# Conditional matrices followed by a low-rank adapter: the first two pairs of batches in a new order

## The diff under test

On SP the load of B (`b_raw`) and of the second half of B21 go out before the wait for the indices, and B12 before the condition matrices; the load of x of pair 2 waits for four sums of quarters in place of five. B11 is loaded in four parts in place of two. On PE ten matmuls on the identity stand ahead of everything; in pair 0 the last product, into `b_ps`, stands ahead of the low rank, and its first two finals move into the step of pair 1, behind the product with A; the two others move back by one product each. On ACT and DVE the lists of pairs 0 and 1 are reordered: the third part of B right behind the two others, `w_low(2)` ahead of the sums of z, T3 ahead of N4, the split of T3 ahead of N4's sum.

```diff
         wc_loaded = sem("wc_loaded")
         a_loaded = sem("a_loaded")
         b_sel_loaded = [sem(f"b_sel_loaded{j}") for j in range(2)]
-        b11_loaded = [sem(f"b11_loaded{h}") for h in range(2)]
+        b11_loaded = [sem(f"b11_loaded{k}") for k in range(KH)]
         b21_loaded = [sem(f"b21_loaded{h}") for h in range(2)]
         b12_loaded = sem("b12_loaded")
         b22_loaded = sem("b22_loaded")
...
             load_x0(2)
             load_x0(3)
             sp.dma_start(scal[:, :], scalings).then_inc(scal_loaded, 16)
+            sp.dma_start(b_raw, b_t).then_inc(b_loaded, 16)
             load_w(B21[:, 0:1024], KH, 2, 0, b21_loaded[0])
+            load_w(B21[:, 1024:2048], KH + 2, 2, 0, b21_loaded[1])
             sp.wait_ge(idx_loaded, 32)
             conds, adapters = picks(0)
             load_a(adapters)
-            load_w(B21[:, 1024:2048], KH + 2, 2, 0, b21_loaded[1])
-            sp.dma_start(b_raw, b_t).then_inc(b_loaded, 16)
             load_w(B22, KH, KH, HALF, b22_loaded)
+            load_w(B12, 0, KH, HALF, b12_loaded)
             load_wc(conds)
-            load_w(B12, 0, KH, HALF, b12_loaded)
 
             sp.wait_ge(x0_lo_ready, 4)
             sp.wait_ge(xa_done, 1)
...
             sp.wait_ge(out_act_ready, 1)
             store(0, Z11)
 
-            sp.wait_ge(t_ready, 5)
+            sp.wait_ge(t_ready, 4)
             load_x(2, 1)
             step(1, 0)
             with sp.Fori(1, NP // 2 - 1) as i:
...
                                           skip_group_check=True)
                 return mm
 
+            def warm_up():
+
+                pe.wait_ge(ident_ready, 1)
+                for _ in range(10):
+                    nc.tensor.matmul(xa_ps[:, 0:P], ident[:, :], ident[:, :], start=True, stop=True)
+
             def first_pair():
 
                 for k in range(KH):
...
                     mm = first_product(d_ps, 3, 5, k, True)
                 mm.then_inc(first_done, 1)
 
-                for k in range(KH):
-                    if k % 2 == 0:
-                        pe.wait_ge(w_lo_ready, 9 + k // 2)
-                    mm = first_product(d_ps, 1, 1, k, False)
-                mm.then_inc(first_done, 1)
+                for bank, block in ((d_ps, 1), (b_ps, 0)):
+                    for k in range(KH):
+                        if k % 2 == 0:
+                            pe.wait_ge(w_lo_ready, 9 + k // 2)
+                        mm = first_product(bank, block, 1, k, False)
+                    mm.then_inc(first_done, 1)
                 pe.wait_ge(xa_lo_ready, 2)
                 pe.wait_ge(b_sel_loaded[0], 64)
                 low_rank(c_ps, 0, 0).then_inc(lr11_done, 1)
                 pe.wait_ge(b_sel_loaded[1], 64)
+                low_rank(d_ps, 1, 0)
                 low_rank(a_ps[0], 1, 0)
-                low_rank(a_ps[0], 1, 1)
-                low_rank(d_ps, 1, 0).then_inc(lr1_done, 1)
-
-                for k in range(KH):
-                    mm = first_product(b_ps, 0, 1, k, False)
-                mm.then_inc(first_done, 1)
+                low_rank(a_ps[0], 1, 1).then_inc(lr1_done, 1)
                 low_rank(b_ps, 0, 1).then_inc(lr12_done, 1)
-                pe.wait_ge(wc_lo_ready, 1)
-                final(0, Z11)
-                final(0, Z22)
 
             def step(p, slot, nth, second=False):
 
...
 
                 if not second:
                     pe.wait_ge(z_lo_ready, 4 * p - 4)
-                product(0, final_z12)
+                product(0, None if second else final_z12)
 
                 pe.wait_ge(xa_lo_ready, 2 * p)
                 pe.wait_ge(x_loaded[slot], 16 * (nth + 1))
                 xa_product(p, slot)
+                if second:
+                    pe.wait_ge(wc_lo_ready, 1)
+                    final(0, Z11)
+                    final(0, Z22)
 
                 pe.wait_ge(z_sum_ready, 3 * p)
-                product(1, final_z21)
+                product(1, final_z12 if second else final_z21)
 
                 pe.wait_ge(m1_ready, p + 1)
-                product(2)
+                product(2, final_z21 if second else None)
 
                 product(3)
                 pe.wait_ge(xa_lo_ready, 2 * p + 2)
...
                 low_rank(a_bank, 1, 1).then_inc(lr1_done, 1)
                 product(6, final_z22)
 
+            warm_up()
             first_pair()
             step(1, 0, 0, second=True)
             with pe.Fori(1, NP // 2) as i:
...
                     act.wait_ge(final_done, 4 * p)
                 nc.scalar.copy(wc_hi[:, :, :], wc_raw[:, :, :]).then_inc(wc_hi_ready, 1)
 
-            for h in range(2):
-                act.dma_start(B11[:, 1024 * h:1024 * (h + 1)].rearrange("p (k o) -> p k o", k=2),
-                              w_t[2 * h * P:2 * (h + 1) * P, 0:HALF].rearrange("(k p) o -> p k o", p=P)
-                              ).then_inc(b11_loaded[h], 16)
+            for k in range(KH):
+                act.dma_start(B11[:, HALF * k:HALF * (k + 1)], w_t[k * P:(k + 1) * P, 0:HALF]
+                              ).then_inc(b11_loaded[k], 16)
 
 
             x0_high(0)
...
                 w_high(0, slice(512 * k, 512 * (k + 1)))
             x0_high(2)
             x0_high(3)
-            act.wait_ge(b21_loaded[0], 16)
-            w_high(3, slice(0, 1024))
+            for h in range(2):
+                act.wait_ge(b21_loaded[h], 16)
+                w_high(3, slice(1024 * h, 1024 * (h + 1)))
 
             act.wait_ge(first_done, 2)
             nc.scalar.copy(m5[:, :], a_ps[0][:, :]).then_inc(m5_ready, 1)
-            act.wait_ge(b21_loaded[1], 16)
-            w_high(3, slice(1024, 2048))
             xa_high(0)
             act.wait_ge(b_loaded, 16)
             act.wait_ge(scal_loaded, 16)
             b_high(0)
             b_high(1)
+            act.wait_ge(b_diff, 1)
+            b_high(2)
 
             nc.scalar.copy(m1[:, :], a_ps[1][:, :]).then_inc(m1_ready, 1)
             for h in range(2):
                 act.wait_ge(eye_added, 6 + 2 * h)
                 w_high(5, slice(1024 * h, 1024 * (h + 1)))
-            act.wait_ge(b_diff, 1)
-            b_high(2)
             nc.scalar.copy(u2[:, :], a_ps[1][:, :]).then_inc(u2_ready, 1)
             for h in range(2):
                 act.wait_ge(t_ready, h + 1)
...
             x_high(1, 1, 0, 0, second=True)
             act.wait_ge(t_ready, 3)
             w_high(2)
+            act.wait_ge(b_saved, 96)
+            x_high(2, 1, 0, 0, second=True)
             z_high(0, Z11, None, first=True)
             z_high(0, Z22, None, first=True)
-            act.wait_ge(b_saved, 96)
-            x_high(2, 1, 0, 0, second=True)
+
+            act.wait_ge(z_lo_ready, 1)
+            take_m1(1, a_ps[1])
             act.wait_ge(first_done, 3)
             x_high(3, 1, 0, 0, second=True)
+            xa_high(1)
             z_high(0, Z12, None, first=True)
             out_copy(0, Z11, first=True)
-
             z_high(0, Z21, a_ps[0], first=True)
             out_copy(0, Z22, first=True)
+            act.wait_ge(t_ready, 4)
+            w_high(4)
+            take_m5(1)
             act.wait_ge(first_done, 6)
             x_high(4, 1, 0, 0, second=True)
             x_high(5, 1, 0, 0, second=True)
+            wc_high(1)
+            take_u2(1, a_ps[1])
             x_high(6, 1, 0, 0, second=True)
-            take_m1(1, a_ps[1])
-            xa_high(1)
             act.wait_ge(t_ready, 5)
-            w_high(4)
-            take_m5(1)
-            wc_high(1)
-            act.wait_ge(t_ready, 4)
             w_high(6)
+            z_high(1, Z11, a_ps[1])
             x_high(0, 2, 1, 0)
-            take_u2(1, a_ps[1])
             x_high(1, 2, 1, 0)
+            z_high(1, Z22, a_ps[1])
             x_high(2, 2, 1, 0)
-            z_high(1, Z11, a_ps[1])
             x_high(3, 2, 1, 0)
-            z_high(1, Z22, a_ps[1])
-            x_high(4, 2, 1, 0)
             z_high(1, Z12, a_ps[1])
             out_copy(1, Z11)
+            x_high(4, 2, 1, 0)
             x_high(5, 2, 1, 0)
 
             def step(p, slot, nth, next_nth, last=False):
...
                 if not first:
                     dve.wait_ge(stored[c], 16 * p)
                 else:
-                    dve.wait_ge(t_ready, 4)
+                    dve.wait_ge(t_ready, 5)
                 nc.vector.tensor_copy(out_sb[c], out_ps[c % 2][:, :]).then_inc(out_dve_ready, 1)
 
 
...
             w_low(3, 5, slice(0, 1024))
             w_low(3, 6, slice(1024, 2048))
             xa_low(0)
-            b_low(0)
-            b_low(1)
+            for c in range(3):
+                b_low(c)
             w_low(5, 7, slice(0, 1024))
             w_low(5, 8, slice(1024, 2048))
-            b_low(2)
             dve.wait_ge(b12_loaded, 16)
             for h in range(2):
                 cols = slice(1024 * h, 1024 * (h + 1))
...
             right_sum(T2, B22, T1)
             x_low(0, 1, 0)
             x_low(1, 1, 0)
+            w_low(2, 11)
             z_sum(0, Z11, None, first=True)
```

(34 more changed lines are left out.)

## What the kernel has to compute

```python
w = weights[conditions]                         # 128 x 128 for each batch
x = x + jnp.einsum('bct,bcd->bdt', x, w)
H = jnp.einsum('btd,od->bto', x, W)             # W is 1024 x 1024
xa = jnp.einsum('btd,brd->btr', x, A[adapter_idx])
delta = jnp.einsum('btr,bor->bto', xa, Bm[adapter_idx])
x = x + H + delta * scalings[adapter_idx][:, None, None]
```

## The kernel as it stood

| what | value |
|---|---|
| time, median of 3 runs (lowest to highest) | 1565.05 us (1564.62 to 1567.57) |
| the profiled execution's own time, and its span | 1566.41 us, 1564.6 us |
| granted TensorE clock, mean | 0.997 |
| PE busy | 1540.6 us (98%) |
| DVE, ACT, POOL busy | 869.5 (56%), 629.1 (40%), 469.1 (30%) us |
| share of PE in the chain that ended last | 95% |

### Its profile

How to read it: one execution, slowest core, us unless ns; L and a number is a source line. 1 busy time by engine, 2 the same in 40 slices (tenths; PEclk the granted TensorE clock), 3 DMA queues, 4 the chain that set the end, 5 groups by cost and what they waited for, 6 DMA issues and landing times.

```text
span 1564.6 us, 28879 instructions
## 1 busy us (share of the span) xinstructions
PE 1540.6 (98%) x8461; PEld 1254.2 (80%) x8461; DVE 869.5 (56%) x1170; ACT 629.1 (40%) x1230; POOL 469.1 (30%) x459
## 2 busy tenths in 40 slices
PE   6899999999999999999999999999999999999998
PEld 4688888888888888888888888888888888888887
DVE  6856556555555555465565555554655655555543
ACT  5433434343444334343434443343434344433432
POOL 4322323223223223232233232232322332322320
PEclk9999999999999999999999999999999999999999
DMA  7444454454454444544544544445445445445442
GB/s 254 150 159 140 140 172 128 144 179 126 147 161 134 157 143 138 171 129 143 180 125 147 160 136 157 144 138 170 129 143 180 125 147 161 135 157 145 137 144 81
DMA packets 119280, 232.99 MB, mean 149 GB/s; under 512 B 17762, under 2 KB 50532, under 8 KB 119268
## 3 DMA queue, kind: packets, MB, share of 16 engines
q1 hardware_dynamic: 118724, 231.81, 47.7%
q10 hardware_dynamic: 544, 1.05, 0.2%
HBM read 164.10 MB, written 68.68 MB: 149 GB/s over the span
## 4 chain that ended last, share of the span: by engine, by line
PE 95%; issue 2%; POOL 1%; DMA 1%; SPq 0%; DVE 0%; ACT 0%; POOLq 0%; ACTq 0%
PE a_ps L302 43%; PE b_ps L302 23%; PE c_ps L302 11%; PE xa_ps L312 4%; PE out_ps L326 4%; PE out_ps L328 4%; PE out_ps L327 4%; PE a_ps L318 2%; PE b_ps L318 1%; PE c_ps L318 1%; DMA arena<-w_t_dram 1%; POOL x_sum L832 0%; DMA cond_sb<-cond_dram 0%; POOL wc_raw L848 0%; POOL x_sum L836 0%
## 5 line engine op out<-in xcount | busy, mean ns | idle before, releaser
L302 PE MATMUL a_ps<-w_parts,x_hi 128*128 128x512 f32 x2016 | 620.6, 389 | 0.0
L302 PEld LDWEIGHTS a_ps<-w_parts,x_hi 128*128 128x128 f32 x2016 | 378.4, 188 | 78.5
L302 PE MATMUL a_ps<-w_parts,x_lo 128*128 128x512 f32 x1008 | 392.1, 389 | 0.0
L302 PE MATMUL b_ps<-w_parts,x_hi 128*128 128x512 f32 x1008 | 319.1, 398 | 0.0
L682 DVE TENSOR_TENSOR x_lo<-x_sum,x_hi 128x512 fp32r<-128x512 f32 x252 | 224.1, 889 | 129.6 <-ACT x_hi L494 129.5
L302 PEld LDWEIGHTS b_ps<-w_parts,x_hi 128*128 128x128 f32 x1008 | 184.9, 188 | 47.8 <-issue 12.5
L302 PEld LDWEIGHTS a_ps<-w_parts,x_lo 128*128 128x128 f32 x1008 | 189.2, 188 | 39.3
L302 PE MATMUL b_ps<-w_parts,x_lo 128*128 128x512 f32 x504 | 196.3, 389 | 0.0
L508 ACT CAST z_parts<-m 128x512 fp32r<-128x512 f32 x128 | 79.6, 622 | 279.0 <-DVE m L699 279.0
L853 POOL TENSOR_TENSOR wc_lo<-wc_raw,wc_hi 128x256 fp32r<-128x256 f32 x64 | 48.2, 753 | 477.3 <-ACT wc_hi L539 477.3
L699 DVE TENSOR_TENSOR m<-c_ps,m 128x512 f32<-128x512 f32 x64 | 44.3, 692 | 214.9 <-PE c_ps L318 214.9
(11 more groups left out here) (80 smaller groups left out, 1934.6 us busy)
## 6 DMA issues: line engine op xcount, KB each, us to landing
b_sel<-b_scratch SPq DMA_DIRECT2D x512, 128.0 KB, 2.7
out_dram<-arena SPq DMA_DIRECT2D x256, 256.0 KB, 3.1
x_raw<-x_t_dram SPq DMA_DIRECT2D x32, 1024.0 KB, 5.4
arena<-x_t_dram SPq DMA_DIRECT2D x31, 1024.0 KB, 5.7
a_sel<-a_t_dram SPq DMA_DIRECT2D x128, 128.0 KB, 5.0
wc_raw<-cond_w_dram SPq DMA_DIRECT2D x128, 64.0 KB, 2.6
arena<-w_t_dram SPq DMA_DIRECT2D x2, 1024.0 KB, 9.0
arena<-w_t_dram ACTq DMA_DIRECT2D x2, 512.0 KB, 5.6
```

The lines of the kernel that those rows point to most:

```text
L302: mm = nc.tensor.matmul(bank[:, :], lhs[s][:, t], w_parts[s][:, v, k, :], start=OPENS[s] and k == 0 and v == 0 and lhs is x_hi, stop=k == ...
```

## Forecast, written ahead of the run

PE was taken to bound the kernel, hardly waiting in the steady steps. The terms -5.2 - 2 - 2.4 - 1 - 0.5 + 2 summed to -9.1 us, giving 1556.0 us, range 1552.0 to 1560.0 us.

## Measured

About level: a run takes 0.23% less time than it did.

The changed kernel takes 1562.64 us (median of 12 runs, 1561.44 to 1563.73); the kernel before, run beside it, 1566.20 us (12 runs, 1564.0 to 1568.11). The ratio is 0.9977, with a 95% interval of 0.9968 to 0.9986: 3.6 us faster, where 9 us were forecast.

What follows compares the result with a forecast made beforehand.

Steps and rivals of the forecast that it cites:

- the place and the sign: First two pairs: gains there reach the end undiminished; faster by over 0.2% with chance 0.90, slower with 0.03.
- The twelve matmuls moved into the wait for b_sel: PE, pair 0: the twelve matmuls into b_ps fill some 2.7 us of the b_sel waits.
- the wait for u2: PE's 2.36 us wait behind two whole-quarter splits on ACT: goes with T3 before N4, 2.4 us.
- the main step: PE's b_sel waits: B's third part at least 3 us sooner, saving and reading back too; 5.2 us, about 2 us low clock.
- the size of one term: PE's 3.96 us wait for pair 1's first final: stays nearly whole, say 3.5 us, counted as -0.5 us.
- POOL's sums of pair 2: They begin when x lands; T3 earlier brings that load forward by about as much as PE comes forward.
- a new wait of 2 us ahead of the finals of pair 0: Finals of pair 0 ahead of product 1, DVE's 2.29 us split of T2 ahead of their sums: costs about 2 us.
- ten matmuls ahead of everything and B11 in quarters: PE's start: the first products begin on a warmer clock, estimated gain 1 us.

## Looking back

### Why the prediction was too large

The change makes the kernel 3.6 us faster (1566.20 to 1562.64 us, ratio 0.9977, 0.9968 to 0.9986), and the cause is one of its parts: in pair 0 the twelve matmuls of the last product run while PE would wait for b_sel, the adapters' B read back from the scratch, instead of after that wait at the low clock. With that order alone undone, the kernel took 1566.33 us, 1.0002 (0.9993 to 1.0012) of the kernel before. Without it, all other parts together gave nothing that can be measured. The forecast was 9.1 us.

- **Right: the place and the sign.** The forecast had the steady steps pass on what the first two pairs win: PE reached the product with A of pair 2 4.6 us earlier, and the span shrank by 4.7 us. The twelve matmuls moved into the wait for b_sel, as forecast, and the wait for u2, a copy on ACT that the low rank of pair 1 needs, went (2.36 us, 2.4 forecast).
- **Wrong, the main step: that saving B to the scratch and reading it back move with its third part, which is made last, so that 5.2 us of waits for b_sel go, and 2 us of low clock with them.** The third part was indeed made 5 us sooner (18.66 us instead of 23.73 us), and its last store went out 4.16 us sooner (20.55 for 24.71 us). But the first load that waits for the stores went out 0.33 us sooner. The loads ahead, the last of them x of pair 1, keep the transfer engines full until about 22 us, and the 1.5 MB of stores then drain until about 30 us, at 193 GB/s (218 GB/s in that stretch before). In the six kernels of this case that make the stores first, whose last store went out between 20.55 and 24.71 us, the reading back began 14.6 to 15.0 us behind the issue of that load of x. The waits went from 3.84 and 1.35 us to 2.09 and 1.55 us, 1.55 us in place of 5.2, and a pair of matmuls behind them still took 1.06 us. With pair 0's b_sel filled from an early scratch with other data instead, so without that wait, the kernel took 1559.84 us, 2.8 us less. The forecast had looked at when a store is issued, not at when the queue lets it through.
- **Wrong, the size of one term: that the 3.96 us wait of pair 1's first final falls to 3.5 us.** It grew to 5.63 us. With the wait for u2 gone, PE stood 6.2 us ahead there, and POOL's sums of pair 2 began 5.6 us earlier (53.97 for 59.61 us), about as forecast. But the final waits for a copy at the end of a list on DVE that starts behind pair 0's finals and holds T3, two quarter splits and N4; and four of its groups run at 1.75 to 2.78 us beside POOL's sums for 0.68 to 2.29 us without. POOL slows as well: from the start of the sums to the end of `wc_lo`, which the final needs too, it took 10.65 us for 9.04 us before. Both lists ended about 0.1 us ahead of the final. So 1.67 us of the 2.36 us came back. With `wc_lo` ahead of POOL's sums and the sums behind the copy the wait was 3.35 us and the kernel took 1561.36 us; with T3 put into DVE's idle time the wait was 3.55 us and the kernel took 1561.36 us as well. The intervals of these two overlap with the changed kernel's, so their worth rests on the traces more than on the times.
- **Wrong, in the other direction: a new wait of 2 us ahead of the finals of pair 0.** There was none, which by luck brought the result nearer to the forecast. PE came to them only at 43.25 us, because b_sel was late; DVE had made the low parts by 40.1 us. With b_sel early, A of pair 1 loaded early and POOL's sums later, this wait appeared: 1.85 us.
- **Open: ten matmuls ahead of everything and B11 in quarters, 1 us forecast for a warmer clock.** PE's first pair of matmuls took 0.73 us, where it took 1.22 us before, though the granted clock reads 1.00 from 7 to 9 us in both; the product with A began 0.47 us sooner and waited 0.53 us for A. Then the wait for b_sel takes it all. It isn't steady either: with the low rank put ahead of the last product again, and the same ten matmuls, the first pair took 1.22 us. Their own worth wasn't run alone.

With b_sel early, A of pair 1 loaded early and POOL's sums behind the copy, all in one kernel, the time was 1557.27 us, 5.4 us below the changed kernel. The gain had fallen 5.5 us short of the 9.1 us forecast, so these waits are of the size of what was missed. They aren't an exact account of it, since other terms missed in the other direction, and the early load of A was no part of the forecast.

### What to carry to other kernels

When a producer is moved earlier, follow its transfer to the landing: what is queued ahead, and the rate at which it drains, decide when the consumer is released, and an earlier issue may buy next to nothing: here a store issued 4.16 us sooner let its reader go 0.33 us sooner. Work that needs nothing from a late transfer belongs in front of the wait for it; without that one move this change gained nothing that could be measured. And when one wait is taken away, see which list the next wait hangs on before the gain is booked: here it was a list on another engine, and that engine was slowed by a third.

### What the runs showed of the hardware

- Stores of 2 KB rows into a scratch whose outer dimension is 8 ran at 193 GB/s with a DMA share of 0.50, where loads before them ran at 383 GB/s with a share of 1.04.
- A DVE subtraction of 128x512 with both inputs in SBUF took 0.68 us alone and 1.75 us beside a POOL sum; POOL's sums took 1.28 us at the shortest and 3.31 us beside such subtractions (at 58.51 us). A DVE sum with one input in PSUM took 0.68 us in both cases.
- Behind waits of 3.35 and 3.55 us of PE the first matmul took 0.47 us and the granted clock stayed at 1.00 from 60 to 76 us (2.4 GHz); behind waits of 3.96 and 5.63 us it took 0.76 and 0.77 us, and the mean granted clock from 60 to 76 us was 0.89 and 0.79, so part of that stretch ran at 1.2 GHz. The length of the wait doesn't decide alone: with b_sel early and POOL's sums later, the first matmul behind a wait of 2.44 us took 0.47 us, but the granted clock from 62 to 64 us was 0.50. In the kernel with T3 earlier the two executions with a mean clock of 0.999 took 1558.65 and 1558.83 us, the other five, at 0.994 to 0.997, took 1561.24 to 1562.28 us: the clock behind such a wait may explain the step between them; only one of the seven was traced.
